# Transposes directly behind the scores, and a preparation by blocks of heads, in a decoder layer

**Profile.** One profiled execution on the slowest core, in us unless ns is written; L12 is line 12 of the kernel. 1 busy time (PEld: TensorE's weight loads), 2 busy tenths in 40 slices (PEclk: granted clock), 3 DMA queues, 4 the chain that ended last, 5 costly groups with the idle time before them and its releaser, 6 DMA issues. The chain is left out here.

```text
span 1073.0 us, 20403 instructions
## 1 busy us (share of the span) xinstructions
PE 945.6 (88%) x7237; PEld 654.1 (61%) x7237; DVE 776.8 (72%) x1433; ACT 610.9 (57%) x1719; POOL 448.3 (42%) x802
## 2 busy tenths in 40 slices
PE   0778898989899999976668899999999999999995
PEld 0646677767677767754334566666666666666673
DVE  7888888898989888887656457657575765757554
ACT  0547989898989888886557764322322332333121
POOL 0001223232323232323157754847567485756420
PEclk9988999999999999988779999999999999999998
DMA  9689666666667676572059865435543553454001
GB/s 366 190 182 172 121 115 122 118 127 118 125 120 139 120 137 121 113 162 60 20 172 248 222 154 128 120 88 123 148 121 102 128 134 92 113 140 114 21 11 30
DMA packets 70870, 138.35 MB, mean 129 GB/s; under 512 B 5008, under 2 KB 41936, under 8 KB 65392
## 3 DMA queue, kind: packets, MB, share of 16 engines
q1 hardware_dynamic: 70768, 137.04, 54.7%
HBM read 103.38 MB, written 16.86 MB: 112 GB/s over the span
## 5 line engine op out<-in xcount | busy, mean ns | idle before, releaser
L575 ACT ACTIVATE probs<-ps_s,neg_bias 128x256 f32<-128x256 f32 x512 | 237.4, 487 | 55.6 <-DVE neg_bias L791 54.2
L1175 PE MATMUL ps_c<-w_qkv,prod_hi 128*128 128x512 f16 (+3 forms) x1024 | 217.4, 303 | 11.4 <-POOL prod_lo L1324 6.3
L1324 POOL TENSOR_TENSOR prod_lo<-prod,prod_hi 128x1024 f16<-128x1024 f32 x64 | 141.3, 2213 | 143.9 <-ACT prod_hi L1258 119.7
L783 DVE TENSOR_REDUCE row_max<-ps_s 128x4 f32<-128x1024 f32 x128 | 156.4, 1222 | 54.9 <-PE ps_s L383 54.1
L394 PE MATMUL ps_p<-x_halves,w_qkv 128*128 128x256 f16 x1344 | 159.5, 276 | 6.3 <-DVE qk L797 6.3
L1218 PE MATMUL ps_h<-y_hi,w_qkv 128*128 128x256 f16 x704 | 158.4, 273 | 0.0
L1218 PE MATMUL ps_h<-y_lo,w_qkv 128*128 128x256 f16 x704 | 158.4, 273 | 0.0
L1175 PE MATMUL ps_c<-w_qkv,prod_lo 128*128 128x512 f16 (+3 forms) x512 | 148.8, 303 | 0.0
L394 PEld LDWEIGHTS ps_p<-x_halves,w_qkv 128*128 128x128 f16 x1344 | 132.4, 99 | 25.8 <-DVE qk L797 8.7
L1175 PEld LDWEIGHTS ps_c<-w_qkv,prod_hi 128*128 128x128 f16 x1024 | 99.5, 99 | 75.9 <-issue 14.2
L1426 DVE SCALAR_TENSOR_TENSOR g<-h,ffn_scal,ps_h 128x256 f32<-128x256 f32 x88 | 41.9, 476 | 129.4 <-ACT h L1289 129.4
(11 more groups left out here) (204 smaller groups left out, 1665.2 us busy)
## 6 DMA issues: line engine op xcount, KB each, us to landing
stack<-qk SPq DMA_DIRECT2D x84, 256.0 KB, 5.9
x_halves<-in_ctx_gate SPq DMA_DIRECT2D x16, 1024.0 KB, 9.4
xT<-in_ctx_gate SPq DMA_DIRECT2D x16, 1024.0 KB, 7.2
w_chunk<-in_wffn SPq DMA_DIRECT2D x8, 1056.0 KB, 10.3
toeplitz<-filt_halves_dram SPq DMA_DIRECT2D x8, 1024.0 KB
w_qkv<-toeplitz SPq DMA_DIRECT2D x32, 256.0 KB, 4.7
late_pieces<-in_wpieces SPq DMA_DIRECT2D x7, 768.0 KB, 7.8
stack<-in_xT SPq DMA_DIRECT2D x4, 1024.0 KB, 8.8
```

Source lines behind the costliest of these rows:

```text
L575: ins = act.activation(probs[:, slot % 4, w, s, :], ps_s[:, 2 * (slot % 2) + w, s, :], ACT.Exp, bias=neg_bias[:, slot % 2, w, s:s + 1], sc ...
L783: dve.tensor_reduce(row_max[:, hp], ps_s[:, 2 * hp:2 * hp + 2], AX, ALU.max).then_inc(max_done, 1)
L1175: ins = pe.matmul(ps_c[:, n % 2, mb * P:D], x[:, h % 2, cols].rearrange("p g i j -> p (g i j)"), toep[:, h % TOEP_SLOTS, half, 0:D - mb * ...
L1324: pool.tensor_tensor(prod_lo[:, h % 2, at], prod[:, h % 2, at], prod_hi[:, h % 2, at], ALU.subtract).then_inc(lo_ready, 1)
```

**Old kernel.**

| what | value |
|---|---|
| time, median of 3 runs (lowest to highest) | 1073.99 us (1073.91 to 1077.39) |
| profiled execution: time, span | 1074.77 us, 1073.0 us |
| busy in the span: TensorE (PE), VectorE (DVE), ScalarE (ACT), GpSimd (POOL) | 945.6, 776.8, 610.9, 448.3 us |
| idle of ScalarE before the exponentials, waiting for `neg_bias`, whole span | 54.2 us |
| stacked transfers (`stack<-qk`) | 84, 5.9 us from issue to landing |
| granted TensorE clock, 60 to 75 us and 110 to 455 us | 0.77 and 1.00 |

**Computes.**

```python
# B, S, D = 8, 256, 512; 16 heads of 32
q1, k1, q2, k2, v = (heads(x @ w.T) for w in (q1_w, k1_w, q2_w, k2_w, v_w))
attn1 = softmax(einsum('bhqd,bhkd->bhqk', q1, k1) / sqrt(32))
attn2 = softmax(einsum('bhqd,bhkd->bhqk', q2, k2) / sqrt(32))
out = einsum('bhqk,bhkd->bhqd', attn1 - lam * attn2, v)
x = layernorm(x + merge(out) @ o_w.T)
```

**Change tried.**

- On TensorE the transposes stand directly behind the scores of a slot, and belong to the head four slots back instead of three. On ScalarE the copy to `mixedT` stands ahead of a slot's exponentials instead of behind them. The drain does four heads' transposes instead of three.
- In the preparation the q and k weights are converted in quarters, one block of four heads at a time, and TensorE waits for the quarter it needs. q and k of blocks 2 and 3 lie in what is later `mixedT`, so each block has its own buffer. Twelve stacked transfers carry both softmaxes at once in place of 24.
- The v weight's `lo` half, and the output weight's conversion (`hi` on ScalarE, `lo` on GpSimd), are done in the first step; both halves of the first v are made there too, in slots 3 and 5.
- The context's maximum is taken over the first and second steps, from buffers of its own; its reduction over the partitions is done by GpSimd instead of TensorE. The ScalarE, not VectorE, sums the first chunk of the feed-forward weights. The output halves have five buffers instead of four. Toeplitz writes are spread over other slots.

```diff
-INV_LAG, SPREAD_LAG, MIX_LAG, TR_LAG, PV_LAG, O_LAG, O_HI_LAG, O_LO_LAG = 1, 2, 2, 3, 4, 5, 5, 5
+INV_LAG, SPREAD_LAG, MIX_LAG, TR_LAG, PV_LAG, O_LAG, O_HI_LAG, O_LO_LAG = 1, 2, 2, 4, 4, 5, 5, 5
+QK_PARTS = 4 * NBLK
+def part_count(i, blk):
+    return i // 2 * 2 * NBLK + 2 * blk + i % 2 + 1
+def part_of(whole, blk):
+    return whole.rearrange("p (c n) -> p c n", c=KC)[:, :, blk * P:(blk + 1) * P]
+V_LO_SLOTS, UNSCALE_SLOT = (1, 2), 4
+OUT_HI_SLOTS, OUT_LO_SLOTS = (6, 10), (7, 11)
+CTX_MAX_AT = ((0, 4), (0, 6), (0, 10), (0, 13), (0, 14), (1, 1), (1, 3), (1, 5))
+CTX_SUM_AT, CTX_ALL_AT, CTX_SCALE_AT = (1, 5), (1, 6), (1, 8)
...
+        qk_early = mixedT[:].rearrange("p h k s -> p (h k s)").bitcast(F16).rearrange("p (b i w s) -> p b i w s", b=2, i=4, w=2)
+        qk_at = lambda blk: qk[:, blk] if blk < 2 else qk_early[:, blk - 2]
...
@@ SP, preparation @@
-            for p in range(PAIRS):
-                w, blk = p // NBLK, p % NBLK
-                sp.wait_ge(qk_lo, p + 1)
+            for blk in range(NBLK):
+                sp.wait_ge(qk_lo, NBLK + blk + 1)
                 for row, halves in enumerate(STACK_HALVES):
-                    sp.dma_start(stack[HD * row:HD * row + HD, blk, :, :, w, :], qk[:, blk % 2, halves, w, :]).then_inc(stacked[blk], 16)
+                    sp.dma_start(stack[HD * row:HD * row + HD, blk, :, :, :, :], qk_at(blk)[:, halves, :, :]).then_inc(stacked[blk], 16)
...
@@ PE, step: behind the scores of the slot @@
+                    if (at := lagging(b, par, slot, TR_LAG, now)) is not None:
+                        q, h, _ = at
+                        pe.wait_ge(mix_done, q * H + h + 1)
+                        wait(pe, mixedT_ready, q * H + h)
+                        for kb in range(SB):
                             for s in range(SB):
+                                ins = pe.matmul(ps_t[:, kb, s * P:s * P + P], mixed[:, h % 2, s, kb * P:kb * P + P], ident[:],
+                                                start=True, stop=True, is_transpose=True, skip_group_check=True)
+                        ins.then_inc(tr_done, 1)
...
@@ PE, step, behind the product with v @@
                         ins.then_inc(pv_done, 1)
-                    if (at := lagging(b, par, slot, TR_LAG, now)) is not None:
-                        q, h, _ = at
-                        pe.wait_ge(mix_done, q * H + h + 1)
-                        wait(pe, mixedT_ready, q * H + h)
...
-                        ins.then_inc(tr_done, 1)
...
@@ PE, preparation @@
                 for i in range(2):
-                    pe.wait_ge(t["w_lo_ready"], w_at + i + 1)
+                    pe.wait_ge(t["w_lo_ready"], part_count(w_at + i, blk))
...
-            pe.wait_ge(t["w_lo_ready"], 6)
-            v_product(0, 0)
-            pe.wait_ge(qk_lo, PAIRS)
+            pe.wait_ge(qk_lo, PAIRS - 2)
             pe.wait_ge(ident_ready, 1)
             steps(pe, step, drain)
...
@@ ACT, step: the copy ahead of the exponentials @@
                     if (at := lagging(b, par, slot, TR_LAG, now)) is not None:
                         q, h, _ = at
...
                         act.wait_ge(tr_done, q * H + h + 1)
                         act.copy(mixedT[:, h % PER_BLK, :, :], ps_t[:]).then_inc(mixedT_ready, 1)
+                    act.wait_ge(bias_ready, b * H + slot + 1)
+                    wait(act, mix_done, b * H + slot - 3)
...
@@ POOL, first step @@
+                    if now == FIRST and slot in OUT_LO_SLOTS:
+                        k = OUT_LO_SLOTS.index(slot)
+                        pool.wait_ge(t["w_hi_ready"], QK_PARTS + 2 + k)
+                        pool.tensor_scalar(weight_half(staged(5), k), weight_half(staged(5), k), t["scale"][:, CO:CO + 1], None, ALU.mult).then_inc(out_scaled, 1)
+                        pool.wait_ge(out_scaled, k + 1)
+                        pool.tensor_tensor(weight_half(t["w"](1, 5), k), weight_half(staged(5), k), weight_half(t["w"](0, 5), k), ALU.subtract)\
+                            .then_inc(out_lo_ready, 1)
...
@@ DVE, preparation @@
-            weight_lo(dve, t, staged(0), 0)
-            weight_lo(dve, t, staged(1), 1)
+            for blk in range(NBLK):
+                qk_weights(0, blk)
             scale_of(1)
...
+            qk_weights(1, 0)
+            pair_lo(0)
+            qk_weights(1, 1)
+            pair_lo(1)
+            qk_weights(1, 2)
+            pair_lo(2)
+            qk_weights(1, 3)
+            pair_lo(3)
+            score_unscale()
+            pair_lo(4)
             weight_max(4)
             weight_max(5)
...
```

More of the change, by code:

```diff
@@ L243, in attention @@
         wsum = sb("wsum", [P, 3], F32)
[L244 to L247, removed]
+        ctx_loaded = [sem(f"ctx_loaded{c}") for c in range(CTX_CHUNKS)]
+        ctx_chunk = lambda c: t["y1T"][:, c - 1, :] if c else resid[:].rearrange("p s n -> p (s n)")
+        cmax_done, cmax_ready, ctx_all_done = sem("cmax_done"), sem("cmax_ready"), sem("ctx_all_done")
+        out_scaled, out_lo_ready, table_loaded = sem("out_scaled"), sem("out_lo_ready"), sem("table_loaded")
         ctx_chain, ctx_scale_ready, ones_ready = sem("ctx_chain"), sem("ctx_scale_ready"), sem("ones_ready")
@@ L252, in attention @@
         block = ctx.enter_context(nc.Block())
+        weight_half = lambda whole, k: whole[:, k * KC * D // 2:(k + 1) * KC * D // 2]
         def steps(eng, step, drain):
@@ L264, in lagging @@
             if slot >= lag:
-                return (b, slot - lag, par) if now["attend"] else None
+                return b, slot - lag, par
             return (b - 1, slot - lag + H, 1 - par) if now["close"] else None
@@ L310, in step @@
                 for blk in range(NBLK):
-                    if now == FIRST and blk < 2:
-                        for c in ((3, 4, 5), (6, 7))[blk]:
-                            load_ctx(c)
                     if now == LAST and blk == 1:
                         first_loads()
-                    if now["attend"] and blk == 2:
+                    if blk == 2:
                         wait_alone(sp, resid_done, b * SB, passed)
@@ L329, in step @@
                             sp.dma_start(stack[HD * row:HD * row + HD, blk, :, :, :, :], qk[:, blk % 2, halves, :, :]).then_inc(stacked[blk], 16)
-                    if now["project"] and blk == TOEP_BLOCK:
-                        toeplitz(n)
+                    if (b, blk) in TOEP_AT:
+                        toeplitz(TOEP_AT[b, blk])
             def drain():
@@ L368, in v_product, with y1_transposes @@
                 ins.then_inc(v_done, 1)
+            def y1_transposes(q, k):
+                for c in range(2):
+                    for s in range(SB):
+                        ins = pe.matmul(ps_g[:, c * S + s * P:c * S + s * P + P],
+                                        y1[:, q % 2, s, (2 * k + c) * P:(2 * k + c + 1) * P], ident[:],
+                                        start=True, stop=True, is_transpose=True, skip_group_check=True)
+                ins.then_inc(yT_done, 1)
             def step(b, par, now):
@@ L371, in step @@
                 n, m = b + 1, b - 1
-                if now["project"]:
-                    pe.wait_ge(x_lo_ready, (n + 1) * 2)
                 for slot in range(H):
[L375 to L381, removed]
+                    blk, j = slot // PER_BLK, slot % PER_BLK
@@ new lines, in step @@
+                    if j == 0:
+                        pe.wait_ge(stacked[blk], stack_count(b))
+                    wait(pe, exp_done, b * H + slot - 1)
+                    if now == FIRST and slot == 1:
+                        pe.wait_ge(qk_lo, PAIRS)
+                    for w in range(2):
+                        for s in range(SB):
+                            ins = pe.matmul(ps_s[:, 2 * (slot % 2) + w, s, :], stack[:, blk, j, 0, w, s * P:s * P + P],
+                                            stack[:, blk, j, 1, w, :], start=True, stop=True)
@@ L385, in step @@
-                        ins.then_inc(scores_done, 1)
+                                ins = pe.matmul(ps_t[:, kb, s * P:s * P + P], mixed[:, h % 2, s, kb * P:kb * P + P], ident[:],
+                                                start=True, stop=True, is_transpose=True, skip_group_check=True)
+                        ins.then_inc(tr_done, 1)
                     if now["project"] and slot % 2 == 0:
                         blk, w_at = slot // 4, slot % 4
-                        wait(pe, qk_lo, n * PAIRS + slot // 2)
+                        if slot == 0:
+                            pe.wait_ge(x_lo_ready, (n + 1) * 2)
@@ L391, in step @@
+                        if n > 1 or slot > 0:
+                            pe.wait_ge(qk_lo, n * PAIRS + slot // 2)
                         for i in range(2):
@@ L420, in step @@
                             for k, (o, w) in enumerate(((o_hi, w_hi), (o_lo, w_hi), (o_hi, w_lo))):
-                                ins = pe.matmul(ps_g[:], o[:, c, s * P:s * P + P], w4(w, 5)[:, c, :],
```

(124 more changed lines are left out.)

202 lines of the change are left out of this document (104 added, 98 removed).

**Estimate beforehand.** The prediction took the preparation's serial chain of conversion, projection and attention as the bound around the change. It summed 1074 - 12 + 4 - 2 + 3 = 1067 us, then took off 3 us for 1064 us, range 1052 to 1073.

**After the run.** Slower: a run takes 1.0% more time than it did.

The changed kernel takes 1086.84 us (median of 4 runs, 1084.38 to 1089.04) where the kernel before takes 1075.6 us beside it (median of 4): 1.010 times as long, with a 95% interval of 1.0079 to 1.0122. It is slower. The profiled execution has a span of 1084.6 us against 1073.0 us.

What follows compares the result with a forecast made beforehand.

Steps and rivals of the forecast that it cites:

- The earlier start of the scores: Preparation: projections start near 31.5 us, eight pairs end near 54 us, first scores near 55 us, 12 us earlier.
- The steady steps: Attention's steady steps: later copy of the transposed head, partly offset by earlier scores, loses 0.3 us a step, 2 us in all.
- The four buffers: Preparation: four buffers take away the waits for stacked transfers, within the 12 us earlier first scores.
- The moved work: First step: first v half and conversion of v and output weights, charged 4 us, with mixing ratios queueing on GpSimd.
- Two smaller gains: Some 2 us back from earlier context chunk loads; 3 us more from TensorE without its gap between 57 and 67 us.
- The strongest way to a slower time: Over a microsecond more on 30 v-product waits, GpSimd's conversion stalling the first step: 1082 us; chance of slower 0.08.

**Why the prediction was wrong.**

The main cause of the slower time is two waits that the change itself makes in the first two steps. One is ScalarE's 9.57 us in the first step for stacked transfers that are sent late. The other is GpSimd's reduction of the context's maximum over the partitions in the second step, which holds GpSimd for 14.9 us and the mix for 8.44 us. With early q and k in another tile and without the reduction the kernel took 1071.64 us in place of 1086.84, and with the transfers sent pair by pair and without the reduction 1071.63 us; before the change it took about 1075.

- **The earlier start of the scores** was predicted at 55 us, 12 us earlier, with the projections starting near 31.5 us and eight pairs ending near 54 us. They started at 30.85 us and ended at 53.99 us without a gap, and the scores stood at 56.26 us. This part was right.
- **The steady steps** were predicted to lose 0.3 us each, because the copy of the transposed head stands behind the q/k copy and, in one slot, behind a weight sum. They lost 0.3 to 0.4 us each (56.6 to 56.9 or 57.0 us), and the wait at the product with v grew from 11.6 to 14.7 us over 215 us. With this order alone the kernel before took 3.1 us more; the drain's fourth transpose is in that number, and so are 2.9 us that the first step lost and 2.5 us that the last step gained, neither of them foreseen. For a steady step this term was right.
- **The four buffers** were said to take away the waits for stacked transfers. This is the first step of the prediction that failed. The waits left the preparation, but the bytes did not leave the DMA engines: twelve transfers at 2.05 us each, now all sent after 47.6 us instead of 24 halves sent from 41.75 us on, the last of them landing at 79.78 us instead of 73.28, and the new buffers lie in the tile of the transposed mix, which the first step needs from its slot 4 on. With buffers elsewhere the copy's wait went and 5.6 us of it came back four slots later, at the q/k copy that waits for the second step's transfers (1079.27 us). With the transfers sent by pairs from 38.94 us, into the same shared tile, it went and did not come back (1080.49 us, with 2.2 us lost again ahead of the first row maximum).
- **The moved work** was charged with 4 us in all. This is the term that was mis-sized: the first two steps took 24.6 us more, 3.3 of which the order of the transposes takes by itself. The charge counted the time of v and of the conversions, and of the waits that a moved piece puts on others only one, the mixing ratios behind the output weight on GpSimd. That wait did not come: in the first step the mix waits for no ratio. The reduction over the partitions was not priced at all, although it moved from TensorE to GpSimd in the middle of the loop, and GpSimd makes the ratios of every slot there. Without it the kernel took 1078.32 us, 8.5 us less.
- **Two smaller gains** were added, 2 us because the context loads earlier and 3 us because TensorE, without its gap, should lose less time afterwards. No run isolates them. The second does not show in the granted clock: over the first step it was 0.92 before and 0.90 after, over the second 1.00 and 0.93, with a stretch at 0.50 in or behind each of the two waits (75.98 to 86.22 and 164.72 to 171.55 us).
- **The strongest way to a slower time** was named as longer waits at the product with v and a stall from GpSimd's weight conversion. The direction was right, but not the cause: those waits grew by 0.28 us each, not by over a microsecond.

The two cures give back 15.2 us. Of the 11.4 us from the earlier scores 3.1 to 3.4 are then left. The order of the transposes takes 3.1 of the rest; the other 5 us were not isolated by a run. Most of them lie in the first step: with early q and k in another tile and without the reduction it is still 6.6 us longer than before, where the order alone makes it 2.9 us longer, and ScalarE waits 5.9 us in it for the second step's transfers. With the transfers sent by pairs that wait is absent, but slot 11 of the first step stays long (6.6 to 7.2 us in two traces, 4.1 before). It is as long in the changed kernel (6.9 us); ScalarE and then TensorE in its timeline:

```profile
106.67 1.27 ACT L129 ACTIVATE w_out<-y,scale 128x1024 f16<-128x1024 f32 x1
...
107.72 0.89 ACT L648 ACTIVATE w_chunk<-w_chunk 128x704 f32<-128x704 f32 x1
...
108.49 0.69 ACT L603 COPY mixedT<-ps_t 128x512 f32<-128x512 f32 x1
...
109.32 1.22 PE L487 MATMUL ps_o<-mixedT,v 128*32 128x256 f32 x16 [3.79 <-ACT mixedT L603]
```

Half of the output weight's conversion now stands ahead of the copy that TensorE waits for, and that wait is 3.79 us. That the conversion causes it is read from this order, not shown by a run.

**What to carry to other kernels.**

When a preparation is shortened, look at what it hid: a transfer or a slow instruction that nothing waited for there can hold up a loop whose engines all depend on one another, and the price of a moved piece is the time for which it holds others up, not its own recorded duration. Merging transfers saves issues but sends the first half later; add up the bytes that are still to be moved when the first consumer arrives, and look for a buffer that shares its tile with something needed sooner. To find such losses, lay the lengths of the loop's steps side by side: here two slots of 128 hold about 19 of the 24.6 us that the first two steps lost.

**What the runs showed of the hardware.**

The reduction over the partitions has a record of 0.38 us. In the preparation the third of its kind started at 52.31 us, 0.14 us after VectorE had finished its input, and VectorE took its result at 54.84 us. In the middle of ordinary GpSimd work it was preceded by 5.84 us and followed by 8.70 us in which GpSimd waited for nothing that the profile shows; with a copy in its place both were gone. The Trainium skill, GPSIMD Engine Reference, section 2.1 Instruction dispatch, says that the first call to a freshly loaded kernel also pays a load of instructions of about 6 us, with no instruction of it visible in a profile. The 5.84 us ahead of the record are near that length, but no run here shows what they are, nor what the 8.70 us behind it are: over those 15 us the queues that carry instructions moved two packets, of 0.02 and 0.01 MB, and two of the same size at the same place with the copy in its stead.

A stacked transfer of 256 KB within SBUF took 2.05 us when the DMA engines were full (128 GB/s), a context chunk of 512 KB from HBM 1.5 us (350 GB/s). The 128 KB ones were somewhat faster with the engines full: 143 GB/s between 46 and 56.6 us in one trace, and 174 GB/s between 46 and 54.8 us in the trace without the reduction, against 131 GB/s for the 256 KB ones over 63.2 to 78.6 us.

After standing idle for 7.32 us in the first of the two waits TensorE came back slower: the first v half took 2.76 us and the second, behind the wait, 5.11 us. The granted clock was 0.50 from 75.98 to 86.22 us, the lower of its two levels, 1.2 GHz.
